# Reordered setup work on GpSimd and ScalarE, and transposes moved behind mask products, in a mixture-of-experts, recurrence and expert-bank kernel

### What does this kernel compute?

```python
# 1. conditioned mixture of experts: 8 experts, 2 for each token, and a shared one
shared = silu(xf @ w1) * (xf @ w3) @ w2
s = sigmoid(concat([xf, tf], -1) @ router_W)
_, topk_idx = top_k(s + router_bias, 2)
...
x1 = (shared + routed) / 3
# 2. time mixing: r, k, v and the decay w from x1 and its shifted copy, then along the sequence
def step(S, inputs):                       # 4 heads of 64
    rt, kt, vt, wt = inputs
    kv = kt[..., :, None] * vt[..., None, :]
    y = einsum('bhi,bhij->bhj', rt, S + u[None, :, :, None] * kv)
    S = wt[..., :, None] * S + kv
    return (S, y)
yn = (y - mean) * rsqrt(var + LN_EPS) * ln_w + ln_b
x = x + yn @ W_o
# 3. condition row: u = gelu(cond @ W_proj + b_proj);  h = u @ W_u + x @ W_e
# 4. expert bank: 16 banks of hidden size 1024, 2 for each token
probs = softmax(h @ Wr + br);  topv, topi = top_k(probs, 2)
out = sum over the 2 of topv * (relu(h @ W1[e] + b1[e]) @ W2[e] + b2[e])
x = x + out
```

### What was edited?

Three things move. In `front` GpSimd builds `pick` and `span` ahead of the waits and the scatter instead of behind them. In the recurrence's loop TensorE transposes the normalised tile n-2 behind the first two mask products of the step instead of ahead of them. In the start of the recurrence ScalarE spreads both parts of chunk 0 at n = -3 (before: at n = -2 and n = -1) and computes the condition columns at n = -1 (before: at n = -3); VectorE clears `A` and `state` at n = -2 instead of ahead of the loop, with `set_up` counted in two steps.

```diff
@@ front, GpSimd
             nc.gpsimd.memset(t["zero"][:], 0.0).then_inc(zeroed, 1)
-            pool.wait_ge(cleared, 16)
-            pool.wait_ge(x_in, 16)
-            pool.wait_ge(places_ready, 1)
-            for tt in range(NT):
-                for k in range(2):
-                    pool.indirect_dma_start(d["rows1"], bass.IndirectOffsetOnAxis(t["a_row"][:, k, tt:tt + 1], 0),
-                                            t["x_tok"][:, tt, :], None).then_inc(rows_out, 16)
             nc.gpsimd.memset(t["pick"][:], 1.0).then_inc(mask_step, 1)
...
             bound(t["span"][:, 1, first:first + CH], -1, -1, [[1, CH]])
+            pool.wait_ge(cleared, 16)
+            pool.wait_ge(x_in, 16)
+            pool.wait_ge(places_ready, 1)
+            for tt in range(NT):
+                for k in range(2):
+                    pool.indirect_dma_start(d["rows1"], bass.IndirectOffsetOnAxis(t["a_row"][:, k, tt:tt + 1], 0),
+                                            t["x_tok"][:, tt, :], None).then_inc(rows_out, 16)
             pool.wait_ge(mask_step, steps)
             pool.wait_ge(rows_out, 32 * NT)
@@ recurrence, TensorE
             if n == -1:
                 pe.wait_ge(wo_in, 16)
                 pe.wait_ge(consts, 1)
-                pe.wait_ge(set_up, 1)
+                pe.wait_ge(set_up, 2)
...
             weigh(n + 1, 0)
             weigh(n + 1, 1)
+            masks(n, 0)
             if n >= 2:
                 turn_yn(n - 2)
-            masks(n, 0)
             weigh(n + 1, 2)
@@ recurrence, ScalarE
         for n in range(FIRST, NT):
             if n == -3:
-                condition_columns()
-            if n == -2:
                 act.wait_ge(set_up, 1)
                 put_apart(0, 0)
-            if n % 2:
+                put_apart(0, 1)
+            if n == -1:
+                condition_columns()
+            if n > 0 and n % 2:
                 put_apart((n + 1) // 2, 1)
@@ recurrence, VectorE
         for l in range(1, LEVELS):
-            nc.vector.memset(half(kq[l][0][:], 1 << l, 1), 0.0)
-        for b in range(B):
-            nc.vector.memset(A[b][:], 0.0)
-        nc.vector.memset(state[:], 0.0).then_inc(set_up, 1)
+            last = nc.vector.memset(half(kq[l][0][:], 1 << l, 1), 0.0)
+            if l + 1 == LEVELS:
+                last.then_inc(set_up, 1)
         dve.wait_ge(set_up, 1)
         for n in range(FIRST, NT):
+            if n == -2:
+                for b in range(B):
+                    nc.vector.memset(A[b][:], 0.0)
+                nc.vector.memset(state[:], 0.0).then_inc(set_up, 1)
+                dve.wait_ge(set_up, 2)
```

### What did one profiled run look like?

One profiled execution on the slowest core, in us unless ns is written; L12 is line 12 of the kernel. 1 busy time (PEld: TensorE's weight loads), 2 busy tenths in 40 slices (PEclk: granted clock), 3 DMA queues, 4 the chain that ended last, 5 costly groups with the idle time before them and its releaser, 6 DMA issues.

```text
span 979.1 us, 15043 instructions
## 1 busy us (share of the span) xinstructions
PE 844.3 (86%) x4805; PEld 678.2 (69%) x4805; DVE 402.1 (41%) x1191; ACT 301.4 (31%) x803; POOL 254.0 (26%) x478
## 2 busy tenths in 40 slices
PE   5999389956899988999998753999999999999990
PEld 3655279842445456777777643999999999999990
DVE  0364124326875457778778853011111111111115
ACT  1111022211221375666654341223323223323220
POOL 1037712237300201222223201123222222222220
PEclk9999779996889999999999955899999999999995
DMA  7534069964100200000000006899999999999937
GB/s 265 182 124 172 27 218 355 350 217 134 54 1 1 61 5 1 6 12 6 12 12 12 17 16 216 327 350 333 352 341 334 340 338 343 347 342 345 341 139 263
DMA packets 74978, 178.94 MB, mean 183 GB/s; under 512 B 17731, under 2 KB 44694, under 8 KB 62774
## 3 DMA queue, kind: packets, MB, share of 16 engines
q1 hardware_dynamic: 61542, 148.91, 42.4%
q0 software_dynamic: 9456, 25.83, 7.6%
q10 hardware_dynamic: 3936, 3.68, 1.3%
HBM read 153.61 MB, written 24.77 MB: 182 GB/s over the span
## 4 chain that ended last, share of the span: by engine, by line
PE 41%; DVE 8%; DMA 6%; ACT 4%; issue 3%; POOL 2%; SPq 1%; DVEq 0%; POOLq 0%; ACTq 0%
PE b_yp L513 15%; PE b_hp L504 14%; DMA b_xr<-tokens,b_token 4%; PE wkv_pm L1159 3%; PE wkv_pa L1181 2%; DVE wkv_A L1570 2%; ACT wkv_rp L1379 1%; ACT wkv_yn L1417 1%; PE wkv_pz L1196 1%; PE b_tp L493 1%; DMA b_bb<-in_b 1%; DMA both<-picked 1%; PE wkv_pf L1218 1%; DVE wkv_state L1585 1%; DMA cw_br<-in_br 1%
## 5 line engine op out<-in xcount | busy, mean ns | idle before, releaser
L504 PEld LDWEIGHTS b_hp<-b_xT,b_wa 128*128 128x128 f32 x1504 | 180.1, 197 | 6.9 <-issue 3.7
L504 PE MATMUL b_hp<-b_xT,b_wa 128*128 128x128 f32 x1504 | 180.8, 280 | 3.8 <-DMA b_bb<-in_b 3.2
L543 ACT ACTIVATE b_hT<-b_hp,b_ba 128x128 f32<-128x128 f32 x376 | 102.3, 383 | 250.7 <-PE b_hp L504 250.7
L513 PE MATMUL b_yp<-b_wb,b_hT 128*128 128x256 f32 x752 | 169.9, 379 | 0.0
L513 PEld LDWEIGHTS b_yp<-b_wb,b_hT 128*128 128x128 f32 x752 | 139.3, 190 | 17.0
L604 POOL DMA_INDIRECT picked<-b_yo,b_dest x47 | 46.9, 997 | 254.9 <-DVE b_token L573 229.3
L554 DVE COPY b_xT<-b_tp 128x256 f32<-128x256 f32 x47 | 20.0, 425 | 166.5 <-PE b_tp L493 166.5
L563 DVE TENSOR_TENSOR b_yo<-b_yp,b_bb 128x256 f32<-128x256 f32 x47 | 20.0, 425 | 146.7 <-PE b_yp L513 146.7
L1159 PE MATMUL wkv_pm<-span,rate 128*128 128x512 f32 x128 | 63.3, 625 | 3.8 <-ACT wkv_right L1361 2.0
L1570 DVE COPY_PREDICATED wkv_A<-pick,wkv_pa 128x256 f32<-128x256 int32 x80 | 44.1, 552 | 41.0 <-PE wkv_pa L1181 38.9
L610 POOL DMA_INDIRECT b_xr<-tokens,b_token x47 | 45.4, 966 | 43.8 <-DVE b_token L573 29.7
(11 more groups left out here) (287 smaller groups left out, 1252.7 us busy)
## 6 DMA issues: line engine op xcount, KB each, us to landing
b_wa<-in_W SPq DMA_DIRECT2D x47, 1024.0 KB
b_wb<-in_W SPq DMA_DIRECT2D x47, 1024.0 KB
a_wa<-in_W1e SPq DMA_DIRECT2D x39, 256.0 KB, 3.6
a_wb<-in_W2e SPq DMA_DIRECT2D x39, 256.0 KB, 4.5
b_bb<-in_b SPq DMA_DIRECT2D x47, 128.0 KB
rows<-zero SPq DMA_DIRECT2D x1, 4992.0 KB, 28.6
a_xr<-rows SPq DMA_DIRECT2D x39, 128.0 KB, 4.1
outs<-a_yo POOLq DMA_DIRECT2D x39, 128.0 KB, 3.9
```

Source lines behind the costliest of these rows:

```text
L504: last = nc.tensor.matmul(hp[b % 2][:, c // 4, c % 4, :], wa[b][:, k, c * P:(c + 1) * P], xT[b][:, k, :], start=(k == 0), stop=(k == KC - 1))
L513: last = nc.tensor.matmul(yp[b % 2][:, 0:D], hT[b][:, c, :], wb[b][:, c, :], start=(c == 0), stop=(c == C - 1))
L543: last = nc.scalar.activation(hT[b][:, c, :], hp[b % 2][:, c // 4, c % 4, :], ACT.Relu, bias=ba[b][:, c:c + 1])
```

### What were the times without the change?

| | us |
|---|---|
| median of 3 runs (lowest, highest) | 983.87 (981.31, 987.32) |
| the profiled execution, its own time | 980.73 |
| the profiled execution, span of the trace | 979.1 |

### Faster or slower?

Change in run time: -1.6%.

| | before | after |
|---|---|---|
| median, us (lowest, highest) | 985.6 (981.31, 989.77), 4 runs | 969.43 (964.66, 973.86), 4 runs |
| ratio of the times, 95% interval | | 0.9838 (0.9801 to 0.9876) |
| the profiled execution, its own time | 980.73 | 973.86 |
| its span | 979.1 | 972.2 |

The change made the kernel faster by 1.6%, about 16 us. The two profiled executions are not typical of their kernels: the one of before is near its fastest, the one of after is its slowest.

A forecast was written before the change was run, and what follows sets the result against it. GpSimd was taken to set the front stage's end and TensorE, 92% busy, the pace in mid-recurrence. Sum: 983.9 - 10.9 - 5.5 + 1 = 968.5 us, 8 times in 10 between 963 and 974.

The forecast's parts named there:

- 10.9 us gained at the end of the front stage: Front stage: masks move into GpSimd's idle time, VectorE's copy sets the end, 119.45 - 108.57 = 10.9 us sooner.
- 5.5 us of TensorE's waits gained in the recurrence: Middle of the recurrence: mask products cover five waits of about 1.1 us for ScalarE's normalised tile, 5.5 us gained.
- 1 us lost at the recurrence's start: Recurrence's start: exchanged ScalarE work delays the exponentials of n = -1, partly covered by gaps, about 1 us lost.
- the forecast's strongest way to fail: Front stage ends near 119 us, late columns cost about 2 us net: 986 us; within 1%: 0.06, slower: 0.02.
- 2.7 us more ScalarE work: Recurrence's start: exchanging condition columns (4.4 us) and chunk 0's second half (1.7 us) puts 2.7 us before n = -1's exponentials.

The follow-up runs named there:

- the kernel with both parts moved: Masks and transposes moved, without the reordered start, against the kernel before: 965.62 us beside 985.72, ratio 0.9801 (0.9768 to 0.9835).

### Why was the prediction right: both gains lay where it put them, the loss did not?

The forecast was 968.5 us (963 to 974), and 969.43 was measured. It was a sum of three terms, taken from 983.9 us: 10.9 us gained at the end of the front stage, 5.5 us of TensorE's waits gained in the recurrence, and 1 us lost at the recurrence's start.

**The main cause is the end of the front stage.** GpSimd had built its masks behind the scatter of the tokens' rows, and all engines waited for it. With this build alone moved ahead, the kernel took 973.79 us beside 985.72, a ratio of 0.9895 (0.9853 to 0.9938), and the next stage's row loads started at 109.01 us in place of 122.55. With the build done a second time behind the scatter the kernel took 1002.03 us beside 984.43, and with the build done twice ahead of the scatter 971.08. So 17 us of GpSimd work cost 17 us behind the scatter and nothing measurable ahead of it. Ahead of the scatter GpSimd had idled 56.78 us for the routing. The scattered rows, whose late landing was the forecast's strongest way to fail, didn't hold the stage back.

**The term of 10.9 us was short.** It was counted from the end of the last mask (119.45) to the end of VectorE's copy (108.57). Not counted was the way from there to the next stage: when GpSimd ended last, SyncE issued its first load 3.1 us later (119.45 to 122.55, and 136.72 to 139.81 in the kernel with two builds behind the scatter); when VectorE's copy ended last, 0.27 us later (109.42 to 109.69). What fills the 3.1 us no trace shows. So the loads started 12.9 us sooner in the kernel with the whole change, and 13.5 with the masks moved alone. What arrived in the time with the masks moved alone was 10.3 us by the ratio and 11.9 by the medians. The next stage did not take the difference: from its first product to the projections it took 95.0 us with the masks moved alone, and 95.7 and 94.9 with only the transposes moved and only the start reordered, where the front stage was unchanged. The difference lies within the interval of the ratio, 6 to 14 us.

**The waits for the normalised tile were on the path, as forecast.** TensorE stood 1.11 us ahead of the transpose in every other tile with nothing else queued before it. With the transposes alone moved behind the mask products, the kernel took 978.95 us beside 985.72, a ratio of 0.9939 (0.9909 to 0.997), 6.0 us. The period of two tiles fell from 25.79 us to 24.23. That is 1.56 us and not 1.11. The projection waits for ScalarE's copy of the transposed tile, and starts 3.3 us after the step's mask products in both orders. Counted from the weights ahead of it, that was 1.55 us, and is 1.34 us with the transposes between mask products and weights: the transposes fill time in which TensorE had waited, twice in a period. Against this, TensorE stands 0.55 us ahead of the period's first weights where it stood 0.34, and not every wait was worth its length at first. Ahead of tile 4's weights TensorE then stood 1.81 us in place of 1.02, and the granted clock from 388 to 394 us was 0.74 in the kernel with both parts moved. By tile 6's weights that kernel was only 0.4 us ahead of the one with only the masks moved, counted from the recurrence's start (89.6 against 90.0 us); three chunks later 5.0 us ahead (162.3 against 167.3).

**The loss at the recurrence's start came elsewhere than forecast, and that its waits come to about 1 us is luck.** I had counted 2.7 us more ScalarE work ahead of the exponentials of n = -1 and let gaps cover most of it. There TensorE waits only 0.53 us in the kernel with the whole change. What I missed is that ScalarE can't start to spread chunk 0 at n = -3, as VectorE makes those rows only then: it waits 3.06 us, where it used to compute the condition columns. TensorE has filled both its mask banks by then and idles 2.80 us, where it had waited 0.41; in return a wait of 1.97 us at n = -2 is gone. In sum it waits 3.33 us in place of 2.38, 0.95 us more.

The clock adds to that, and it was in no term of the forecast. From the recurrence's first mask product to TensorE's first wait for turned keys both kernels with the new order took 53.3 us. With the old order three took 50.6 to 50.8, at the full clock throughout; three others (the kernel before, and the two with the masks built twice) took 52.1 to 53.4, with the granted clock at 0.50 (1.2 GHz) for 3 to 4 us at a time. In the kernel with the whole change it was at 0.50 from 347 to 350 us, behind the wait of 2.80 us, and the next 12 mask products took 7.26 us, where they take 5.78 (8 in 3.80 and 4 in 1.98) at 2.4 GHz. That is 1.5 of the 2.5 us between 53.3 and 50.8. That TensorE falls to 1.2 GHz after standing idle is also what the Trainium skill states ("TensorE: Matmul & The Clock Gate", Part 1, the two states); this stretch of the trace agrees. But a wait doesn't settle it: of the six kernels that wait 1.97 us at n = -2, the clock fell behind that wait in two (the kernel before, and the one with the masks built twice ahead of the scatter) and stayed up in four, and with only the start reordered it fell while TensorE worked, ahead of its wait.

Two more drops follow in both kernels with the new order, 53 and 67 us after the first mask product, where none of the six with the old order has one; the two of these with the transposes moved have one at 63. So up to tile 6's weights the kernels with the new order took 93.1 and 93.3 us, and those with the old one 89.3 to 92.6. Behind that the order makes no difference: on to the routing table it took 157.2 us with the whole change against 157.2 and 158.0 with the old start and the transposes moved, and 161.7 with only the start reordered against 161.8 to 162.8. Between traces that share the other parts the new order costs 0.7 to 3.7 us, and about 1 us of that is waiting. By time the start reordered alone gave 987.07 beside 985.72, ratio 1.0019 (0.9994 to 1.0044), and the change without this part 965.62 beside 985.72, ratio 0.9801 (0.9768 to 0.9835), where the whole change had 0.9838. These intervals don't exclude that it costs nothing, and whether the new order brings the drops about or the executions did is not shown.

**The sum.** By the runs with one part each the terms are 10.3 gained, 6.0 gained and 1.9 lost (of 985.7 us, from the ratios), 14.4 together; the whole change gave 16.0 with an interval of 12 to 20, and 15.4 were forecast. By its interval each of the three is known only to 2.5 to 4 us either way, so that 968.5 came within 1 us of 969.43 is luck in part.

**Why the two traces show only 6.9 us.** The projections between the two stages took 98.3 us in the trace of before and 104.7 in that of after. In the kernel with only the masks moved they took 104.7, with only the transposes moved 104.4, with only the start reordered 105.0, and with masks and transposes moved 102.5. The transposes and the reordered start change nothing ahead of the recurrence. So the clock there varies from execution to execution, and the trace of before is the odd one. One who compared only the two traces would have charged 6.4 us to the change. Another 2.6 us lie ahead of them: from the next stage's first product to the first mix product it took 111.7 us before, 114.3 after, and 113.0 and 113.8 in the two kernels with an unchanged front stage.

### What carries over to other kernels?

Ahead of a block's end, ask of each engine's last work whether it needs what it stands behind: an engine that is busy 26% of the time can still set the end of a stage, and work without inputs belongs into its first idle stretch. When TensorE waits for a tile that another engine must still finish, put products in front that don't need it, but look whether those products need a buffer that the same engine has to free. Before moving work earlier on an engine, look when its inputs are made. And before charging a difference of some microseconds between two traces to a change, look at all traces that share the stretch, and at the granted clock in each.

### What did the runs show of the hardware?

TensorE's clock rose at different times in the same program. Its timeline in the kernel after:

```profile
221.53 3.75 PE L809 MATMUL pw<-xxx,maa 128*128 128x512 f32 x4 [3.56 <-DVE xxx L935]
226.04 3.78 PE L814 MATMUL pw<-mix,maa 32*128 32x512 f32 x4 [0.75 <-ACT mix L855]
...
231.65 3.78 PE L814 MATMUL pw<-mix,maa 32*128 32x512 f32 x4
...
241.75 1.98 PE L814 MATMUL pw<-mix,maa 32*128 32x512 f32 x4
```

and in the kernel before:

```profile
231.81 3.75 PE L811 MATMUL pw<-xxx,maa 128*128 128x512 f32 x4 [3.56 <-DVE xxx L937]
236.31 1.98 PE L816 MATMUL pw<-mix,maa 32*128 32x512 f32 x4 [0.75 <-ACT mix L857]
```

The same four products take 3.75 us in both after the same wait of 3.56 us. Then the clock is at 2.4 GHz by the next four in the one trace, and in the other the products at 231.65 still take 3.78 us; those at 241.75 take 1.98. TensorE was busy without a gap from 226.04 on. The granted clock was 0.50 in every 3 us from 227 to 239. A busy TensorE thus worked at 1.2 GHz for some 13 us. From the first mix product to the first product with `wk` it took 17.62 us (226.04 to 243.66) in place of 10.39 (236.31 to 246.70), 7.2 us; over the whole of the projections 6.4 us of that were left.

The end of a block took 3.1 us from GpSimd's last recorded instruction to the next stage's first load (119.45 to 122.55 us in the kernel before), and 0.27 us from VectorE's (109.42 to 109.69 in the kernel after).
